# Batches enter a two-stage attention pipeline one step earlier, with x loaded batch by batch

### What is the reference?

```python
x = x + tanh(g_xattn) * xattn(layernorm(x), ctx, mask)     # 8 values a head over 256 columns
x = x + tanh(g_ffn) * causal(layernorm(x), W_gate, W_qkv)  # 16 values a head over 128 rows

def xattn(target, source, ...):
    q = Wq @ target + bq;  k = Wk @ source + bk;  v = Wv @ source + bv
    dot = mask * (q . k / sqrt(8)) - (1 - mask) * 1e6
    return (softmax(dot) * mask) . v
def causal(x, ...):
    # the gate's best head chooses one k and one v of 16 for each row; all q heads attend to them
    return softmax(causal_mask(q . k_shared / 4)) . v_shared
```

### What was edited?

The cross steps begin at s = -4 instead of -3, and every batch enters four steps ahead, one a step; its projections stand one head earlier (heads 5 and 8). x is loaded per batch behind ctx and mask, with a ring of four semaphores. The mean and variance of batch s + 5 are taken in step s at heads 5, 6 and 7 (before: batch s + 4, at the step's beginning and at heads 0 and 1). The FFN weights are loaded in step 1 and turned by quarters in steps 4 to 7 through one bank, instead of at once in step 0. There are six value buffers instead of five, and the fills at the start are divided anew between VectorE and GpSimd. Cut to its core:

```diff
-V_RING = 5
+V_RING = 6
-        stack_in = [sem(f"stack_in{i}") for i in range(2)]
+        x_loaded = [sem(f"x_loaded{i}") for i in range(RING)]
+        stack_in = [sem(f"stack_in{i}") for i in range(RING)]
...
         def schedule(cross_step, causal_step):
-            for s in range(-3, B + 2):
+            for s in range(-4, B + 2):
                 cross_step(Batch(s))
...
         def entering(s):
-            if s.c == -1:
-                return [(Batch(2), -6), (Batch(3), 0)]
-            b = s + (3 if s.c < -1 else 4)
-            return [(b, 0)] if live(b) else []
+            return [s + 4] if live(s + 4) else []
...
         def moments_due(s):
-            if s.c >= 0:
-                return [s + 4] if live(s + 4) else []
-            return {-3: [Batch(0), Batch(1)], -2: [Batch(2)], -1: [Batch(3)]}.get(s.c, [])
+            return [s + 5] if live(s + 5) else []
+        FFN_WEIGHTS = 4
+        def ffn_weights_due(s):
+            return s.c - FFN_WEIGHTS if 0 <= s.c - FFN_WEIGHTS < 4 else None
...
 # DMA queue
-            def load_x(first, last, signal):
-                sp.dma_start(xs[:, first:last, :], x[first:last].rearrange("b t c -> t b c")).then_inc(signal, DMA)
-            load_x(0, 2, S["x_first"])
+            def load_x(b):
+                sp.dma_start(xs[:, b, :], x[b]).then_inc(x_loaded[b % RING], DMA)
+            load_x(0)
...
-            load_x(2, 4, S["x_second"])
...
             def load_inputs(b):
...
                 sp.dma_start(mask_all[:, b.slot(RING), :], mask[b.index].to_broadcast([P, C]))\
                     .then_inc(in_loaded[b.slot(RING)], DMA)
+                load_x(b.index)
...
             def cross_step(s):
-                load_max(s)
-                if s.c < 0:
+                if s.c < -1:
+                    if s.c < -2:
+                        load_inputs(s + 6)
+                    write_levels(s + 4)
+                    load_stack(s + 4)
+                if s.c >= 0:
+                    load_max(s)
+                    if s.c > 0:
+                        load_stack(s + 2)
                     write_levels(s + 3)
-                    load_stack(s + 3)
-                elif s.c > 0:
-                    load_stack(s + 2)
-                if s.c >= 0:
-                    write_levels(s + 3)
-                load_inputs(s + 5)
-                if s.c == -2:
-                    load_x(4, B, S["x_rest"])
-                if s.c == -1:
+                if s.c >= -1:
+                    load_inputs(s + 5)
+                if s.c == 1:
                     sp.dma_start(wqkv_rows[:, :, :], W_qkv.rearrange("(n p) c -> p n c", p=P)).then_inc(S["qkv_in"], DMA)
                     sp.dma_start(wgate_rows[:, :], W_gate).then_inc(S["qkv_in"], DMA)
...
 # VectorE, step s
                 def moments_part(part, b, mark=None):
                     i = b.slot()
+                    if part == 0:
+                        dve.wait_ge(x_loaded[b.slot(RING)], b.uses(DMA, DMA, RING))
                     return moments(part, b, stats[:, i, :], meanvar[:, i, :], rstd[:, i, :], S["norm_stats"], mark)
...
-                    if h == 1 and s.c >= 0:
+                    if h in (5, 6, 7):
                         for b in moments_due(s):
-                            moments_part(2, b, stat)
-                    for new, off in entering(s):
-                        if h == max(0, 3 + off):
+                            stat = moments_part(h - 5, b, stat)
+                    for new in entering(s):
+                        if h == 3:
...
 # TensorE, step s
-                    if h == 4 and s.c == 0:
-                        pe.wait_ge(S["maxT_copied"], 1)
-                        turn_ffn_weights()
-                    for new, off in entering(s):
-                        if h == 6 + off:
-                            if s.c == 0:
-                                pe.wait_ge(S["wf_copied"], 5)
+                    if h == 10 and ffn_weights_due(s) is not None:
+                        turn_ffn_weights(s, ffn_weights_due(s))
+                    for new in entering(s):
+                        if h == 5:
                             project_qk(new, s if live(s) else None)
-                        if h == 9 + off:
+                        if h == 8:
                             project_v(new)
```

More of the change, by code:

```diff
@@ L223, in flamingo_kernel @@
         for name in (
-            "weights_in x_first x_second x_rest bias_in gates_in bv_in maskrow_in mask_in qkv_in "
+            "weights_in bias_in gates_in bv_in maskrow_in mask_in qkv_in "
             "const_ready pool_chain dve_chain fill_ready ones_in causal_ready w_transposed w_copied "
@@ L302, in _ @@
             sp.dma_start(mask_b[:, :], mask.rearrange("b a c -> (b a) c")).then_inc(S["mask_in"], DMA)
+            sp.dma_start(mask_rows[:, :], mask.rearrange("b a (t p) -> (b a t) p", p=P)).then_inc(S["maskrow_in"], DMA)
+            load_x(1)
+            sp.dma_start(ctx[:, 1, :], ctx_in[1]).then_inc(in_loaded[1], DMA)
+            sp.dma_start(mask_all[:, 1, :], mask[1].to_broadcast([P, C])).then_inc(in_loaded[1], DMA)
             sp.dma_start(bv_all[:, :], bv.rearrange("(a n) -> a n", a=1).to_broadcast([P, P])).then_inc(S["bv_in"], DMA)
-            sp.dma_start(mask_rows[:, :], mask.rearrange("b a (t p) -> (b a t) p", p=P)).then_inc(S["maskrow_in"], DMA)
             for n, v in enumerate((g_xattn, g_ffn)):
@@ L307, in _ @@
                     .then_inc(S["gates_in"], DMA)
-            sp.dma_start(ctx[:, 1, :], ctx_in[1]).then_inc(in_loaded[1], DMA)
-            sp.dma_start(mask_all[:, 1, :], mask[1].to_broadcast([P, C])).then_inc(in_loaded[1], DMA)
-            load_x(2, 4, S["x_second"])
             sp.wait_ge(S["fill_ready"], 1)
@@ L357, in load_stack @@
                                  pairs[b.index][:, :, :, par].rearrange("s n d h c -> (n d) s (h c)"))\
-                        .then_inc(stack_in[b.slot()], DMA)
+                        .then_inc(stack_in[b.slot(RING)], DMA)
                     first += NP * DX
@@ L441, in _ @@
             chain = Chain(pool, S["pool_chain"])
-            nc.gpsimd.memset(one_rows[:, :], 1.0).then_inc(S["fill_ready"], 1)
             chain(nc.gpsimd.memset(ident[:, :], 0.0))
@@ L453, in inverse_std, with fill_values @@
                 nc.gpsimd.tensor_tensor(r[:, 1:2], r[:, 0:1], half_power[:, :], ALU.pow).then_inc(signal, 1)
[L455 to L458, removed]
+            def fill_values(first, last):
+                pool.wait_ge(S["vcols_zero"], 1 if first == 0 else 2)
+                for n in range(first, last):
                     for slot in range(2):
                         view = v_cols[:, n, :, :, :].rearrange("p t (r s j) x -> p (t r) s j x", s=2, j=GROUPS)
-                        last = nc.gpsimd.memset(view[:, :, slot, :, 2 * DX + slot:2 * DX + slot + 1], 1.0)
-                        last.then_inc(S["vcols_ready"], 1)
-                pool.wait_ge(S["vcols_ready"], 2 * V_RING)
+                        nc.gpsimd.memset(view[:, :, slot, :, 2 * DX + slot:2 * DX + slot + 1], 1.0)\
+                            .then_inc(S["vcols_ready"], 1)
+                pool.wait_ge(S["vcols_ready"], 2 * last)
             def fill_causal():
@@ L476, in cross_step @@
             def cross_step(s):
-                for b in moments_due(s):
-                    inverse_std(rstd[:, b.slot(), :], S["norm_stats"], S["rstd_ready"], b)
+                if s.c == -4:
+                    fill_values(0, 2)
+                    inverse_std(rstd[:, 0, :], S["norm_stats"], S["rstd_ready"], Batch(0))
                 if s.c == -3:
-                    fill_values()
+                    fill_values(2, V_RING)
                 if s.c == -1:
                     fill_causal()
-                for new, _ in entering(s):
+                for new in entering(s):
                     levels = qk_levels[:, new.slot()]
@@ L507, in cross_step @@
                     last.then_inc(S["v_ready"], 1)
+                    for b in moments_due(s):
+                        inverse_std(rstd[:, b.slot(), :], S["norm_stats"], S["rstd_ready"], b)
                     pool.wait_ge(S["qk_mid"], new.times(2, 2))
@@ L585, in max_free @@
                 if h == 0:
-                    pe.wait_ge(stack_in[b.slot()], b.uses(STACK_DMAS * DMA, STACK_DMAS * DMA))
+                    pe.wait_ge(stack_in[b.slot(RING)], b.uses(STACK_DMAS * DMA, STACK_DMAS * DMA, RING))
                 reached(pe, S["max_taken"], b, H, h + 1 - len(bank_max))
@@ L659, in turn_back, with turn_ffn_weights @@
                 last.then_inc(S["attnT_mm"], 1)
-            def turn_ffn_weights():
-                pe.wait_ge(S["qkv_in"], 2 * DMA)
-                for part, bank in enumerate((bank_exp[0], bank_exp[1], BANK_PV)):
+            def turn_ffn_weights(s, part):
+                if part == 0:
+                    pe.wait_ge(S["qkv_in"], 2 * DMA)
+                pe.wait_ge(S["x_updated"], s.c - 1)
+                if part < 3:
```

(72 more changed lines are left out.)

### What did one profiled run look like?

The page is one execution under the profiler, slowest core; times in us unless marked ns, Lnnn a source line. Parts: engine busy times, 40 slices in busy tenths (PEclk is TensorE's granted clock), DMA queues, the critical chain, the costliest instruction groups (busy, mean ns, idle before and its releaser), DMA issues.

```text
span 480.6 us, 9285 instructions
## 1 busy us (share of the span) xinstructions
PE 381.6 (79%) x3206; PEld 178.7 (37%) x3206; DVE 363.9 (76%) x939; ACT 267.2 (56%) x620; POOL 171.5 (36%) x298
## 2 busy tenths in 40 slices
PE   3335459889888899888987779987999989989865
PEld 2222033334333334333432233444445445445431
DVE  7214719899989997899988872267999999999951
ACT  2301126787768785778766756454555555545432
POOL 6823304342334332333210001113555555555433
PEclk9999999999989997899989999799999999999965
DMA  3389850775446753477535302202233233223200
GB/s 113 112 164 194 163 157 1 164 147 122 119 109 163 164 131 83 118 165 150 116 82 111 71 4 51 50 1 52 51 94 93 62 90 94 63 70 100 79 14 32
DMA packets 61792, 47.06 MB, mean 98 GB/s; under 512 B 19784, under 2 KB 57114, under 8 KB 61746
## 3 DMA queue, kind: packets, MB, share of 16 engines
q1 hardware_dynamic: 61746, 46.47, 41.3%
HBM read 27.84 MB, written 17.92 MB: 95 GB/s over the span
## 4 chain that ended last, share of the span: by engine, by line
PE 38%; DVE 27%; ACT 9%; DMA 9%; issue 7%; POOL 5%; SPq 4%; POOLq 0%; DVEq 0%; ACTq 0%
PE psum L633 10%; DVE neg_max_f L1168 8%; PE psum L592 8%; DMA stacks<-aug_pairs 5%; ACT probs L860 3%; PE psum L618 3%; POOL qk_rest L491 3%; ACT qk_levels L830 3%; DVE kv_one L1235 3%; PE psum L650 2%; DVE kv_sel L1229 2%; DVE neg_max L1068 2%; PE psum L573 2%; DVE kf_rows L1140 2%; DMA wgate_rows<-in_L_ffn_W_gate 2%
## 5 line engine op out<-in xcount | busy, mean ns | idle before, releaser
L1068 DVE TENSOR_REDUCE neg_max<-psum 128x2 f32<-128x512 f32 x256 | 166.4, 684 | 53.7 <-PE psum L592 52.8
L860 ACT ACTIVATE probs<-psum 128x512 f32<-128x512 f32 x256 | 144.6, 595 | 44.7 <-PE psum L618 42.1
L592 PE MATMUL psum<-stacks 54*128 54x256 bf16 x512 | 97.2, 295 | 33.3 <-DMA stacks<-aug_pairs 22.6
L618 PE MATMUL psum<-stacks 57*128 57x256 bf16 x512 | 95.2, 284 | 0.7
L633 PE MATMUL psum<-probs,v_cols 128*32 128x256 f32 x1024 | 85.4, 407 | 6.5 <-ACT pv_out L830 6.5
L592 PEld LDWEIGHTS psum<-stacks 54*128 54x128 bf16 x512 | 33.0, 97 | 101.2 <-DVE neg_max L1068 48.4
L1168 DVE TENSOR_REDUCE neg_max_f<-psum 128x4 f32<-128x512 f32 x64 | 43.6, 688 | 11.5 <-PE psum L764 11.5
L487 POOL TENSOR_TENSOR qk_f<-qk_raw,mask_all 128x512 f32<-128x512 f32 x16 | 20.3, 1269 | 85.1 <-ACT qk_raw L830 82.4
L521 POOL TENSOR_SCALAR_AFFINE_SELECT probs_f<-probs_f 128x512 f32<-128x512 f32 x64 | 40.8, 649 | 23.2 <-ACT probs_f L926 20.4
L926 ACT ACTIVATE probs_f<-psum 128x512 f32<-128x512 f32 x64 | 36.3, 595 | 6.3 <-PE psum L779 5.2
L830 ACT ACTIVATE qk_raw<-psum,bias_col 128x256 f32<-128x256 f32 x32 | 14.7, 470 | 37.9 <-PE psum L574 37.9
(11 more groups left out here) (130 smaller groups left out, 607.6 us busy)
## 6 DMA issues: line engine op xcount, KB each, us to landing
stacks<-pairs SPq DMA_DIRECT2D x32, 384.0 KB
pairs<-qk_levels SPq DMA_DIRECT2D x32, 192.0 KB, 4.6
pairs<-qk_levels SPq DMA_DIRECT2D x32, 128.0 KB, 4.6
qf_levels<-qf_lev SPq DMA_DIRECT2D x32, 96.0 KB, 1.9
qf_stack<-qf_levels SPq DMA_DIRECT2D x16, 192.0 KB, 2.9
ctx<-in_ctx SPq DMA_DIRECT2D x16, 128.0 KB, 4.4
mask_all<-in_mask_Bx1x_fk SPq DMA_DIRECT2D x16, 128.0 KB, 4.3
pairs<-qk_levels SPq DMA_DIRECT2D x32, 64.0 KB, 4.7
```

Of the source, the lines that this page charges most:

```text
L592: last = mm(psum[:, bank_max[b.times(H, h) % len(bank_max)], t * C:(t + 1) * C], stacks[first:first + MAX_X, b.slot(RING), 0, h // 2, t * ...
L618: last = mm(psum[:, bank_exp[h % 2], t * C:(t + 1) * C], stacks[first:first + ROWS_X, b.slot(RING), 1, h // 2, t * P:(t + 1) * P], stacks[ ...
L860: nc.scalar.activation(probs[:, quad % 2, j, :], psum[:, bank_exp[e % 2], :], ACT.Exp)\
L1068: v.tensor_reduce(out=neg_max[:, nxt.slot(), h % 2, h // 2 * PT:(h // 2 + 1) * PT], in_=psum[:, bank_max[nxt.times(H, h) % len(bank_max)], ...
```

### How fast was the old version?

| | |
|---|---|
| median of 3 runs | 481.2 us |
| profiled execution, its own time | 482.32 us |
| its span in the profile | 480.6 us |
| TensorE busy | 381.6 us (79%) |
| VectorE busy | 363.9 us (76%) |
| ScalarE busy | 267.2 us (56%) |
| GpSimd busy | 171.5 us (36%) |
| mean granted TensorE clock | 0.951 of full speed |
| chain of waits, by engine | PE 38%, DVE 27%, ACT 9%, DMA 9%, issue 7%, POOL 5% |

### What did the forecast say?

The prediction took a cross step of about 14.4 us, with VectorE nearly always busy, to bound the kernel. Its sum was 481 + 100 (steps 1 to 10) - 3 (front and throttling) = 578; it predicted 576 us, range 545 to 608.

### Did it help?

The kernel now needs 22.9% more time.

The changed kernel takes 592.1 us (median of 4 runs, 589.35 to 593.83), the kernel before 482.1 us beside it. The ratio is 1.229, with a 95% interval of 1.221 to 1.238: 110 us slower.

A forecast was written before the change was run, and what follows sets the result against it.

The forecast's parts named there:

- a gain of 5 us from a less throttled TensorE: Whole kernel: pauses of TensorE may spare some of its throttling, -5 us or so, marked as an estimate.
- the queue begins when the turned maxima of head 3 are copied: Each cross step: x issued last, landing at about 169.5, VectorE through head 5 at about 158.4, so it stands about 11 us.
- about 1 us of each wait would be absorbed: Steps 1 to 10: of about 11 us some 10 remain after short idle times are absorbed, +100 us in all.
- the front comes out even: Front: 10.72 us hole and 1.5 MB x load go; step -1 (+6), step 0 (+8) and weight quarters come; 0 to +5 us.
- The rival of the prediction: x loads come early enough, the queue running ahead of VectorE; only the hole counts, about 470 us; chance of faster 0.05.
- The cost of turning the FFN weights by quarters: FFN weights: turning a quarter in each of four steps costs about 2 us, counted within the front's 0 to +5.

### Why was the prediction right?

The main cause of the 110 us is one wait in each cross step. The change takes the mean and variance of batch s + 5 at heads 5 to 7 of step s, and has the x of that same batch issued in step s as the last of the queue's 17 transfers. VectorE, which in the kernel before was busy for 134.2 of the 149.0 us of steps 1 to 10, stood 10.9 us a step for it, 109.0 us in steps 1 to 10. With x issued first in the step and nothing else touched, the kernel took 479.7 us instead of 592.1; with only the late x put into the kernel before, 606.2 us (one run) instead of 482.

The forecast was 576 us (its sum gives 578) and the measured time 592.1. The ten steps are 7.8 us above the forecast, a gain of 5 us from a less throttled TensorE was not seen, and what follows step 10 took 2.7 us more, for which the forecast had no term.

Point by point:

- The prediction said that the queue begins when the turned maxima of head 3 are copied, needs until the mask's issue is over (8.9 us by the old trace) and that x lands about 4 us later. Measured in the changed kernel: x's issue 8.8 us after that of the maxima, landing 4.4 us. The wait was forecast at about 11 us and was 10.9 us on average. Right.
- It said that about 1 us of each wait would be absorbed by VectorE's other idle time, leaving 10 us a step. It was 10.8 us (25.68 us a step against 14.90). This term was mis-sized: ten steps gave 107.8 us, not 100. The waits were 109.0 us, VectorE's busy time fell by 5.9 us, and its other idle time grew from 14.8 to 19.5 us, so nearly nothing was absorbed. TensorE's lower clock in these steps (0.76 of full speed on average, 0.95 before) does not explain the growth by itself: with x issued first the clock was 0.95 and that idle time 20.0 us. What made it grow is not shown.
- It said that the front comes out even, at 0 to +5 us: a hole of 10.7 us, in which VectorE awaits the FFN weights, goes, and waits for x of about 6 and 8 us in steps -1 and 0 come. Step 1 began 0.5 us later than before. The hole went as forecast, but step -1 waited 16.2 us for x, not 6, since the queue reached that load only at 46.5 us, behind the levels and stacks of batches 1 and 2; step 0 waited 7.6 us (forecast 8), and 6.6 us more of waits for x stood earlier in the front. What made up for them was not forecast: VectorE's waits for the score matmuls in the front, 33.5 us before with the hole, are each below 1 us now. The balance was right in part by luck.
- It said that pauses would spare TensorE some throttling, -5 us. This step failed, and already in its direction: in steps 1 to 10 the granted clock fell from 0.95 to 0.76, and a matmul for the maxima took 321 ns on average instead of 281. How much time that cost by itself was not measured.
- The rival of the prediction, that the x loads come early enough because the queue runs ahead of VectorE and only the front's gain counts (470 us), did not come true, because the queue's step begins with a wait for the maxima of the same step. With x issued ahead of that wait the kernel took 479.7 us, not 470; step 1 begins 5.3 us earlier than in the kernel before and not 10.7, and in step -1 VectorE still waited 15.6 us for x.
- The cost of turning the FFN weights by quarters (forecast 2 us) wasn't tried by itself and stays open; with x issued first, all parts of the change together came out between 0.3 and 2.5% faster than the kernel before, by a single execution of 472.5 us, and 0.5% by the medians.

### What carries over to other kernels?

A semaphore wait in one engine's program is only as good as the place of the load in the other's: when a load and its use stand in the same pipeline step, write down what the issuing queue waits for and issues before it, and add the landing. Here moving one 128 KB load ahead of the queue's wait was worth 112 us. Moving a load up in the order is worth less than the issue time saved as long as large transfers stay just ahead of it, since its landing then takes longer: 5.0 us of earlier issue shortened the wait by 2.8 us here. And before a use is moved one step earlier, its load has to be moved with it.

### What did the runs show of the hardware?

The same 128 KB load took a median of 2.2 us to land with only the small maxima ahead of it, 4.2 us behind levels, ctx and mask, and 6.7 us right behind 768 KB of stacks. The three rows are the landing times (min/median/max) of x in the kernels with x behind the maxima, last, and behind the stack, one fence each:

```profile
DMA to landing us min/median/max: 2.1/2.2/3.0
```

```profile
DMA to landing us min/median/max: 3.7/4.2/4.4
```

```profile
DMA to landing us min/median/max: 6.2/6.7/7.0
```

The Trainium skill, page "DMA: Bandwidth & Descriptors", section "Two DMAs through the same engine are not ordered", says that descriptors within one queue of one DMA engine start in order and are pipelined. By that a later load starts behind the descriptors of the earlier ones, and these three medians agree with it.

TensorE's clock fell in its pause. In step 3 of the changed kernel TensorE stood still for 9.4 us, until 149.19, because VectorE waited for x. First windows of that step (columns as above), then its matmuls for the maxima from 130 to 138 and from 148 to 152 us (count, then busy us, mean ns and idle time before):

```profile
134.00:138.00 4.00, 3.82 (x38) 1.65 (x37) 3.18 (x9) 3.04 (x8) 0.00 (x0) 1.00 0.18 32
142.00:146.00 4.00, 0.00 (x0) 0.00 (x0) 0.00 (x0) 0.00 (x0) 0.00 (x0) 0.50 0.98 249
150.00:152.00 2.00, 2.00 (x18) 0.64 (x16) 2.00 (x5) 1.56 (x4) 0.36 (x1) 0.50 0.00 0
156.00:158.00 2.00, 0.92 (x13) 0.48 (x12) 1.83 (x6) 1.49 (x3) 0.20 (x1) 1.00 0.00 0
```

```profile
L598 PE MATMUL psum<-stacks 54*128 54x256 bf16 x15 | 2.8, 272 | 0.4 <-ACT probs L882 0.4
```

```profile
L598 PE MATMUL psum<-stacks 54*128 54x256 bf16 x7 | 2.0, 406 | 9.4 <-DVE neg_max L1073 9.4
```

The granted clock was 1.00 before the pause, 0.50 in it and just behind it (the lower level, 1.2 GHz), and 1.00 again from 156 us; the same matmul took 272 ns and then 406. The Trainium skill, page "TensorE: Matmul & The Clock Gate", section "What's actually happening", has the clock at 1.2 GHz after an idle time, and these rows agree.

In the front the granted clock of the profile can't be taken at its word. In the kernel before it is 1.00 in every 10 us up to 80 us. Its window from 70 to 80 us and its matmuls for the maxima in that window:

```profile
70.00:80.00 10.00, 9.00 (x54) 4.00 (x55) 7.50 (x14) 5.53 (x12) 4.58 (x7) 1.00 0.00 0
```

```profile
L592 PE MATMUL psum<-stacks 54*128 54x256 bf16 x23 | 5.4, 403 | 1.0 <-ACT probs L860 1.0
```

They took 403 ns, as long as behind the pause above, where the clock was 0.50; in the changed kernel the same stretch is marked 0.50 and they took 402 ns. The projections of v show the same from 10 to 78 us: one of their 128x128 matmuls took 461 ns before and 462 after, and 300 ns in the later steps of both. So TensorE ran equally slowly in the two fronts, and the means over the whole execution (0.951 before and 0.831 after) differ in part because one of them was marked 1.00 and the other was not. The duration of one kind of matmul is the safer sign. Why the profile says 1.00 there is not shown.
